# Two copies of x in four-sequence blocks, and later pairs loaded two at a time

## The chip, the cores and the metric

The kernel runs on the eight NeuronCores of one Trainium2 chip, one program on all of them, each core with its own sixteen of the 128 input sequences. No core talks to another. The time is device time of the slowest core, in microseconds (us); a run's number is one such time, and the kernel's is the median of several runs. A core has five engines with queues of their own: TensorE (PE in the rows; its weight loads are PEld), VectorE (DVE), ScalarE (ACT), GpSimd (POOL) and SyncE (SP). Here SyncE issues every transfer between DRAM and the on-chip memory SBUF, on one queue that sixteen DMA engines serve.

## What is computed

Cut to what matters, with the weights' names shortened:

```python
# x: (128, 250, 256)
xp = x.reshape(B, T // 2, 2, C)                                  # T // 2 = 125 rows, C = 256
h = layernorm(einsum('btkc,ock->bto', xp, conv_w) + conv_b) * ln1_g + ln1_b
h = layernorm(gelu(h + mean(xp, axis=2))) * ln2_g + ln2_b        # the audio front end
n = layernorm(h)                                                 # attention, one head, causal
h = h + softmax(mask(n @ qk @ n.T / 16)) @ n @ ov
n = layernorm(h)                                                 # feed-forward, 8-bit activations, ternary weights
gate, up = silu(quant(n) @ tern(w_gate).T), quant(n) @ tern(w_up).T
out = h + quant(gate * up) @ tern(w_down).T
```

Every sequence is independent of the others; `w_gate`, `w_up` and `w_down` are 1 MB each, and their mean absolute value has to be known before they can be made ternary.

## The kernel before

A core's sixteen sequences are eight pairs, 0 to 7. A step of the program is a stage and a number: `conv:6` is the convolution of pair 6, `make_gate:13` the gate product of sequence 13. Four long tables at the top of the file write out, engine by engine, the order in which the steps stand; each engine takes its steps strictly in that order and waits on semaphores for what a step needs, so a step that waits holds everything behind it on its engine.

x comes in twice. `xT` has channels on the partitions (for `conv` on TensorE, line 928), `x_sb` has the 125 rows on the partitions (for the skip path: `skip_sum` on GpSimd, line 381, adds the two halves of a row pair). A pair of either is 500 KB. SyncE issues the loads in the order of the tuple `LOADS` with no wait between them (lines 305 to 321), then the stores of the results, each behind the last step of its pair. `conv:p` waits for the semaphore `loaded_xTp`, `skip_sum:p` for `loaded_xp`, `attn_hi` on ScalarE (line 521) for `qk` and `ov`, `weight_abs` on ScalarE for the three `w_raw`. Both halves of pair 0 of `xT` come as loads of their own (`first_xT0`, `first_xT1`, line 317). An `x_sb` load is two transfers, rows 0 to 111 and rows 112 to 124 (`ROWS`). In DRAM, `x_rows` is (125, 16 sequences, 512) and `x_turned` is (128, 16, 4, 125), both float32: one pair's piece of a row is 4,096 bytes of 32,768, and one pair's piece of a partition of `x_turned` 4,000 bytes of 32,000.

The steps around which the prediction turns, in their order on each engine:

- GpSimd: `skip_sum:1 skip_shift:1 rstd_2:0 ... skip_sum:2 skip_shift:2 var_eps_1:2 rstd_1:2 var_eps_a:0 skip_sum:3 rstd_a:0 rstd_2:1 rstd_1:3 skip_sum:4 attn_lo:1 center_2:3 attn_lo:0 rstd_2:2 ... shift_2:3`. `rstd` steps are line 369, `attn_lo` steps line 403.
- ScalarE: `gelu:0 attn_hi:1 attn_hi:0 gelu_sum:2 gelu_sum:3 square_2:2 ...`, later `... square_2:7 weight_abs:0 norm_2:6 copy_aT:0`.
- VectorE: `... center_2:1` (line 672; it needs `gelu_sum:3`) `stats_1:6 add_skip:4 ... moments_1:3 shift_a:0` (line 695; it needs `rstd_a:0`) `... hT_lo:0 ... scale_1:9`.
- TensorE: `conv:4 turn_h:0 conv:5 make_aT:0 make_scores:0 conv:6 weight_total:0 turn_h:1 conv:7 ...`. `make_aT` (line 948) needs `attn_lo:0` and `hT_lo:0`; `make_scores:0` (line 978) needs `copy_aT:0`, and its PSUM bank is free after `scale_1:9`; `conv:6` needs `xT6`.

## Time and profile before

| | us |
|---|---|
| three runs | 169.98, 170.93, 170.98; median 170.93 |
| profiled execution, slowest core (7) | span 176.1 |
| cores 0 to 5 of the same execution | spans 167.1 to 170.8 |
| core 6 | span 175.7 |

The profiled execution is one execution of its own. Its time is the span of its slowest core, 176.1 us, counted from that core's first instruction to its last; the profile gives no time around the span. Cores 6 and 7 had a mean granted TensorE clock of 0.81 and 0.82 in it, the others 0.94 to 0.97, so those two are longer there than any of the runs. Of the core with the longest span, 7, the page says: PE busy 154.9 us (88%), DVE 134.0 (76%), POOL 124.3 (71%), ACT 113.5 (64%). A row of instructions names the line of the kernel, what is written and read, how many, and in brackets how long the engine sat idle before it and what ended that. "issue" there stands for a wait whose end the profile ties to nothing else.

### The profile page before, as it was taken

Reading aid. Unit: us, or ns where it says so; the run is one execution under the profiler, and the core shown is the slowest. Engines: PE = TensorE matmul, PEld = TensorE weight load, DVE = VectorE, ACT = ScalarE, POOL = GpSimd, SP = SyncE. Lnnn points to the kernel's source line nnn. Section 1 sums busy time; section 2 is a strip of 40 time slices with the busy share of each in tenths; the row PEclk is TensorE's granted clock in tenths of the full one; section 3 lists DMA queues with packets and bytes.
Section 4 is the critical chain, followed back from the end, with each engine's and each line's share of the span. In section 5 each row is a group of like instructions: output and inputs, shape, how many; then the busy total and the mean of one; then the engine's idle time right before and its main releaser. Section 6 shows DMA issues by size and latency. Waiting matters only on the chain.

```text
span 176.1 us, 3140 instructions; the slowest of 8 cores (167.1 to 176.1 us)
## 1 busy us (share of the span) xinstructions
PE 154.9 (88%) x910; PEld 129.3 (73%) x910; DVE 134.0 (76%) x368; ACT 113.5 (64%) x220; POOL 124.3 (71%) x215
## 2 busy tenths in 40 slices
PE   6379566797579988989998999999999999999992
PEld 5258445685567877969895798787989777777892
DVE  0020898479859988699789998969989988868962
ACT  2000102572897894968888798977988887885760
POOL 3002497449998989998899977876658859678550
PEclk9999999578655888888888888888888888888887
DMA  4989999999992000000000000000010200110114
GB/s 86 197 204 246 238 224 258 234 333 405 229 231 84 3 0 6 0 0 0 4 0 0 0 6 2 0 0 4 2 58 0 62 2 0 58 56 6 58 42 134
DMA packets 5370, 15.28 MB, mean 87 GB/s; under 512 B 797, under 2 KB 1431, under 8 KB 4970
## 3 DMA queue, kind: packets, MB, share of 16 engines
q1 hardware_dynamic: 5354, 15.09, 33.4%
q8 instruction: 7, 0.11, 0.3%
q14 instruction: 9, 0.07, 0.1%
HBM read 13.04 MB, written 2.05 MB: 86 GB/s over the span
## 4 chain that ended last, share of the span: by engine, by line
PE 60%; DMA 12%; POOL 10%; SPq 9%; issue 5%; ACT 1%; DVE 1%; POOLq 0%; DVEq 0%
DMA x_sb<-in_x_rows 12%; PE ring L948 10%; PE ring L1043 10%; PE up_ps L1013 9%; PE gate_ps L1013 8%; PE ring L928 6%; PE ring L978 5%; PE ring L1034 5%; SPq L321 4%; POOL rstd L369 3%; PE ring L995 3%; SPq L314 2%; POOL attn_lo L403 2%; PE ring L1004 1%; SPq L301 1%
## 5 line engine op out<-in xcount | busy, mean ns | idle before, releaser
L928 PE MATMUL ring<-conv_sb,xT 128*125 128x256 f32 x128 | 38.3, 455 | 10.3 <-DMA xT<-in_x_turned 6.9
L928 PEld LDWEIGHTS ring<-conv_sb,xT 128*125 128x125 f32 x128 | 27.8, 228 | 16.6 <-DMA xT<-in_x_turned 7.8
L381 POOL TENSOR_TENSOR x_sb<-x_sb 125x512 f32<-125x512 f32 x8 | 11.2, 1396 | 21.6 <-DMA x_sb<-in_x_rows 21.5
L835 DVE TENSOR_TENSOR u<-u,up_ps 125x1024 f32<-125x1024 f32 x16 | 19.4, 1212 | 4.3 <-PE up_ps L1013 4.3
L577 ACT ACTIVATE u<-gate_ps,step_gate 125x1024 f32<-125x1024 f32 x16 | 17.8, 1114 | 4.9 <-PE gate_ps L1013 4.7
L369 POOL TENSOR_TENSOR rstd<-var_eps,neg_half 125x2 f32<-125x2 f32 x24 | 19.1, 799 | 1.0 <-DVE var_eps L682 0.4
L1013 PE MATMUL gate_ps<-w_tern,qT 128*125 128x512 bf16 x64 | 19.6, 437 | 0.0
L1013 PE MATMUL up_ps<-w_tern,qT 128*125 128x512 bf16 x64 | 19.6, 437 | 0.0
L840 DVE TENSOR_REDUCE u_max<-u 125x1 f32<-125x1024 f32 x16 | 19.3, 1204 | 0.1
L1043 PE MATMUL ring<-w_tern,uT 128*125 128x256 bf16 x128 | 19.3, 306 | 0.0
L1043 PEld LDWEIGHTS ring<-w_tern,uT 128*125 128x125 bf16 x128 | 17.0, 157 | 1.3
L443 POOL TENSOR_SCALAR u<-u,u_scale 125x1024 f32<-125x1024 f32 x15 | 16.8, 1121 | 0.4
L478 ACT ACTIVATE rows<-rows 125x512 f32<-125x512 f32 x3 | 1.9, 633 | 19.9 <-DVE rows L729 19.9
L584 ACT ACTIVATE uT<-ring 128x1000 bf16<-128x1000 int16 x11 | 11.0, 1004 | 3.1 <-PE ring L1034 1.9
L437 POOL TENSOR_SCALAR n<-n,q_scale 125x256 f32<-125x256 f32 x16 | 9.7, 611 | 4.6 <-DVE q_scale L820 4.3
L1013 PEld LDWEIGHTS up_ps<-w_tern,qT 128*125 128x125 bf16 x64 | 9.3, 157 | 4.0
L454 POOL TENSOR_TENSOR rows<-ffn,rows 125x256 f32<-125x256 f32 x11 | 8.0, 727 | 5.9 <-ACT ffn L593 5.8
L1013 PEld LDWEIGHTS gate_ps<-w_tern,qT 128*125 128x125 bf16 x64 | 9.1, 157 | 3.9
L978 PE MATMUL ring<-hT,aT 128*125 128x125 f32 x64 | 10.7, 323 | 1.4 <-ACT aT L534 1.4
L1034 PEld LDWEIGHTS ring<-ident_b,u 125*128 125x128 bf16 x128 | 9.6, 108 | 2.9 <-issue 1.7
L948 PE MATMUL ring<-hT_hi,attn_lo 128*128 128x250 f32 x32 | 8.2, 342 | 3.9 <-POOL attn_lo L403 2.2
L978 PEld LDWEIGHTS ring<-hT,aT 128*125 128x125 f32 x64 | 9.9, 233 | 2.2 <-ACT aT L534 1.9
(133 smaller groups left out, 418.2 us busy)
## 6 DMA issues: line engine op xcount, KB each, us to landing
x_sb<-in_x_rows SPq DMA_DIRECT2D x8, 448.0 KB
xT<-in_x_turned SPq DMA_DIRECT2D x7, 500.0 KB, 15.9
out_rows<-rows SPq DMA_DIRECT2D x7, 224.0 KB
w_raw<-in_w_gate SPq DMA_DIRECT2D x1, 1024.0 KB, 23.4
w_raw<-in_w_up SPq DMA_DIRECT2D x1, 1024.0 KB, 25.3
w_raw<-in_w_down SPq DMA_DIRECT2D x1, 1024.0 KB, 27.4
conv_sb<-in_conv_w SPq DMA_DIRECT2D x2, 256.0 KB, 5.8
vec<-in_vectors SPq DMA_DIRECT2D x2, 256.0 KB, 12.0
```

The costliest lines, as they stand in the source:

```text
L369: pool.tensor_tensor(rstd[k][0:T, pair(p)], var_eps[k][0:T, pair(p)], neg_half[0:T, :], ALU.pow).then_inc(signal(f"rstd_{k}", p), 1)
L381: pool.tensor_tensor(x_sb[0:T, pair(p), 0:C], x_sb[0:T, pair(p), 0:C], x_sb[0:T, pair(p), C:2 * C], ALU.add).then_inc(signal("skip_sum", p ...
L443: pool.tensor_scalar(values, values, u_scale[0:T, i:i + 1], ROUNDER, ALU.mult, ALU.add).then_inc(signal("u_round", i), 1)
L577: act.activation(u[0:T, i % UBUFS, :], gate_ps[0:T, :], ACT.Silu, scale=step_gate[0:T, i:i + 1]).then_inc(signal("silu", i), 1)
L835: dve.tensor_tensor(u[0:T, i % UBUFS, :], u[0:T, i % UBUFS, :], up_ps[0:T, :], ALU.mult).then_inc(signal("times_up", i), 1)
L840: dve.tensor_reduce(u_max[0:T, i:i + 1], u[0:T, i % UBUFS, :], AX_X, ALU.max, apply_absolute_value=True).then_inc(signal("u_max", i), 1)
L928: pe.matmul(dst, xT[:, PAIR * p + n, j, :], conv_sb[:, j, :], start=(j == 0), stop=False)
L948: last = pe.matmul(dst, lhsT_of(lhsT, d), rhs_of(rhs, d), start=(k == 0 and d == 0), stop=(k == len(passes) - 1 and d == CC - 1))
L978: last = pe.matmul(dst[0:T, n * T:(n + 1) * T], aT[:, p % 2, e, n * T:(n + 1) * T], hT[:, p % 2, e, n * T:(n + 1) * T], start=(e == 0), st ...
L1013: last = pe.matmul(dst[0:T, hh * FH:(hh + 1) * FH], qT[:, (i // PAIR) % 2, c * PAIR + i % PAIR, 0:T], wT[:, c, hh * FH:(hh + 1) * FH], sta ...
L1034: last = pe.transpose(bf16_bank(dst, FC)[:, j, 0:T], rounded(u[0:T, i % UBUFS, j * P:(j + 1) * P]), ident_b[0:T, 0:T])
L1043: last = pe.matmul(dst[0:T, 0:C], uT[:, i % 2, j, 0:T], wdT[:, j, :], start=(j == 0), stop=(j == FC - 1))
```

## The change

The host lays `x_rows` out as four blocks (125, 4 sequences, 512) and `x_turned` as four blocks (128, 4 sequences, 4, 125), each block contiguous. Pairs 0 and 1 are still loaded one at a time out of block 0 (pieces of 4,096 bytes of 8,192, and 4,000 of 8,000). From pair 2 on a load brings a whole block: `xT2` is pairs 2 and 3, `xT4` pairs 4 and 5, `xT6` pairs 6 and 7, and so `x2`, `x4`, `x6`; `x3`, `x5`, `x7`, `xT3`, `xT5` and `xT7` are gone. `loaded_x` gives the odd pairs their partner's semaphore. No step of a compute engine moves.

```diff
--- before.py
+++ after.py
@@ -120,8 +120,8 @@
 ENGINE_OF = {step: name for name, steps in ORDERS.items() for step in steps}
 
 
-LOADS = ("conv_w0", "first_xT0", "conv_w1", "first_xT1", "bias", "xT1", "x0", "ln1", "xT2", "x1", "ln2", "xT3", "x2",
-         "qk", "ov", "xT4", "x3", "xT5", "x4", "w_raw0", "w_raw1", "w_raw2", "xT6", "x5", "xT7", "x6", "x7")
+LOADS = ("conv_w0", "first_xT0", "conv_w1", "first_xT1", "bias", "xT1", "x0", "ln1", "xT2", "x1", "ln2", "x2",
+         "qk", "ov", "xT4", "x4", "w_raw0", "w_raw1", "w_raw2", "xT6", "x6")
 
 
 LAST_READER = {
@@ -142,7 +142,10 @@
 
 
 def build_audio_tower(nc, x_rows, x_turned, conv_w, vectors, qk, ov, w_gate, w_up, w_down, out):
-    T, NSEQ, C2 = x_rows.shape
+    QUADS, T, C2 = x_rows.shape
+    C2 //= 2 * PAIR
+    PAIRS = 2 * QUADS
+    NSEQ = PAIR * PAIRS
     C = C2 // 2
     CC = C // P
     KC = 2 * CC
@@ -150,9 +153,8 @@
     FC = F // P
     FH = 512
     TS = T + T % 2
-    PAIRS = NSEQ // PAIR
     ATT_SCALE = float(C) ** -0.5
-    assert T <= P and C == 2 * P and F == 2 * FH and PAIR * C == FH and NSEQ % PAIR == 0
+    assert T <= P and C == 2 * P and F == 2 * FH and PAIR * C == FH
 
     ROWS = [(0, 112), (112, T)]
 
@@ -276,6 +278,12 @@
         def rounded(values):
 
             return values.bitcast(BF16).rearrange("p (c two) -> p c two", two=2)[:, :, 0]
+
+        def loaded_x(name, p):
+            return loaded[f"{name}{p if p < 2 else p - p % 2}"]
+
+        def both_pairs(p):
+            return slice(PAIR * p, PAIR * p + 2 * PAIR)
 
         def pair(p):
             return slice(PAIR * p, PAIR * p + PAIR)
@@ -311,14 +319,22 @@
                                  ).then_inc(loaded[name], 16)
                 elif name.startswith("xT"):
                     p = int(name[len("xT"):])
-                    sp.dma_start(xT[:, pair(p), :, :], x_turned[:, pair(p), :, :]).then_inc(loaded[name], 16)
+                    seqs = pair(p) if p < 2 else both_pairs(p)
+                    sp.dma_start(xT[:, seqs, :, :].rearrange("p n j t -> p (n j t)"),
+                                 x_turned[p // 2, :, :] if p >= 2 else x_turned[0, :, PAIR * KC * T:2 * PAIR * KC * T]
+                                 ).then_inc(loaded[name], 16)
                 elif name.startswith("first_xT"):
                     n = int(name[len("first_xT"):])
-                    sp.dma_start(xT[:, n, :, :], x_turned[:, n, :, :]).then_inc(loaded[name], 16)
+                    sp.dma_start(xT[:, n, :, :].rearrange("p j t -> p (j t)"),
+                                 x_turned[0, :, n * KC * T:(n + 1) * KC * T]).then_inc(loaded[name], 16)
                 else:
                     p = int(name[len("x"):])
                     for r0, r1 in ROWS:
-                        sp.dma_start(x_sb[r0:r1, pair(p), :], x_rows[r0:r1, pair(p), :]).then_inc(loaded[name], 16)
+                        seqs = pair(p) if p < 2 else both_pairs(p)
+                        src = x_rows[p // 2, r0:r1, :] if p >= 2 else x_rows[0, r0:r1, p * PAIR * 2 * C:
+                                                                             (p + 1) * PAIR * 2 * C]
+                        sp.dma_start(x_sb[r0:r1, seqs, :].rearrange("p n c -> p (n c)"), src
+                                     ).then_inc(loaded[name], 16)
 
             for name in LOADS:
                 load(name)
@@ -377,7 +393,7 @@
                                    ALU.mult).then_inc(signal("shift_2", p), 1)
 
             def skip_sum(p):
-                pool.wait_ge(loaded[f"x{p}"], X_LOADED)
+                pool.wait_ge(loaded_x("x", p), X_LOADED)
                 pool.tensor_tensor(x_sb[0:T, pair(p), 0:C], x_sb[0:T, pair(p), 0:C], x_sb[0:T, pair(p), C:2 * C],
                                    ALU.add).then_inc(signal("skip_sum", p), 1)
 
@@ -921,7 +937,7 @@
                 bank = take_bank("conv", p)
                 for n in range(PAIR):
                     dst = bank[0:T, n * C:(n + 1) * C]
-                    pe.wait_ge(loaded[f"xT{p}" if p else f"first_xT{n}"], 16)
+                    pe.wait_ge(loaded_x("xT", p) if p else loaded[f"first_xT{n}"], 16)
                     for j in range(KC):
                         if j % (KC // 2) == 0:
                             pe.wait_ge(loaded[f"conv_w{j // (KC // 2)}"], 16)
@@ -1082,8 +1098,8 @@
         mine = x[core * own:(core + 1) * own]
         given = dict(
             shared,
-            x_rows=mine.reshape(own, t, 2 * c).transpose(1, 0, 2),
-            x_turned=mine.reshape(own, t, 2, cc, P).transpose(4, 0, 2, 3, 1).reshape(P, own, 2 * cc, t))
+            x_rows=mine.reshape(own // 4, 4, t, 2 * c).transpose(0, 2, 1, 3).reshape(own // 4, t, -1),
+            x_turned=mine.reshape(own // 4, 4, t, 2, cc, P).transpose(0, 5, 1, 3, 4, 2).reshape(own // 4, P, -1))
         maps.append({f"in_{name}": np.ascontiguousarray(a) for name, a in given.items()})
 
     nc = bacc.Bacc("TRN2", target_bir_lowering=False, num_devices=CORES)
```

On SyncE's queue, from the load of `ln1` (the first row in both) on, there stood before:

```order
L301 DMA vec<-in_vectors 128x512
L314 DMA xT<-in_x_turned 128x1000
L321 DMA x_sb<-in_x_rows 112x1024
L321 DMA x_sb<-in_x_rows 13x1024
L301 DMA vec<-in_vectors 128x512
L314 DMA xT<-in_x_turned 128x1000
L321 DMA x_sb<-in_x_rows 112x1024
L321 DMA x_sb<-in_x_rows 13x1024
L305 DMA qk_sb<-in_qk 128x512
L307 DMA ov_sb<-in_ov 128x512
L314 DMA xT<-in_x_turned 128x1000
L321 DMA x_sb<-in_x_rows 112x1024
```

and now:

```order
L309 DMA vec<-in_vectors 128x512
L323 DMA xT<-in_x_turned 128x2000
L336 DMA x_sb<-in_x_rows 112x1024
L336 DMA x_sb<-in_x_rows 13x1024
L309 DMA vec<-in_vectors 128x512
L336 DMA x_sb<-in_x_rows 112x2048
L336 DMA x_sb<-in_x_rows 13x2048
L313 DMA qk_sb<-in_qk 128x512
L315 DMA ov_sb<-in_ov 128x512
L323 DMA xT<-in_x_turned 128x2000
L336 DMA x_sb<-in_x_rows 112x2048
L336 DMA x_sb<-in_x_rows 13x2048
```

`x1` now stands behind a transfer of both pairs 2 and 3; pair 3 of both copies has moved ahead of `qk` and `ov`; after `ov` come both pairs 4 and 5 of each copy and then the weights, so that pair 5 of `x_sb` has moved ahead of the weights, and pair 7 of `xT` into the transfer for which `conv:6` waits.

On GpSimd, from `skip_sum:3` on, there stood before:

```order
L381 TENSOR_TENSOR x_sb<-x_sb 125x2x256 [waits loaded_x3]
L369 TENSOR_TENSOR rstda<-var_epsa,neg_half 125x2 [waits var_eps_a_on_gpsimd]
L369 TENSOR_TENSOR rstd<-var_eps,neg_half 125x2 [waits var_eps_2_on_vector]
L369 TENSOR_TENSOR rstd<-var_eps,neg_half 125x2 [waits var_eps_1_on_vector]
L381 TENSOR_TENSOR x_sb<-x_sb 125x2x256 [waits loaded_x4]
```

and now:

```order
L397 TENSOR_TENSOR x_sb<-x_sb 125x2x256 [waits loaded_x2]
L385 TENSOR_TENSOR rstda<-var_epsa,neg_half 125x2 [waits var_eps_a_on_gpsimd]
L385 TENSOR_TENSOR rstd<-var_eps,neg_half 125x2 [waits var_eps_2_on_vector]
L385 TENSOR_TENSOR rstd<-var_eps,neg_half 125x2 [waits var_eps_1_on_vector]
L397 TENSOR_TENSOR x_sb<-x_sb 125x2x256 [waits loaded_x4]
```

The steps are the same; `skip_sum:3`, the first row, waits for the load for which `skip_sum:2` has waited already.

## Rows read from the trace of the kernel before

**Rows 1.** Spans and clocks of the cores: span, mean granted clock.
```profile
core 0: 167.1 us, clock 0.969
...
core 3: 170.8 us, clock 0.940
...
core 7: 176.1 us, clock 0.819
```

**Rows 2.** Core 3, TensorE in order of time: start us, us, instruction [idle before].
```profile
50.53 2.04 PE L978 MATMUL ring<-hT,aT 128*125 128x125 f32 x8 [1.93 <-ACT aT L534]
54.40 3.75 PE L928 MATMUL ring<-conv_sb,xT 128*125 128x256 f32 x8 [1.83 <-issue]
```

**Rows 3.** Core 0, TensorE in order of time, the start of conv:6.
```profile
51.22 3.73 PE L928 MATMUL ring<-conv_sb,xT 128*125 128x256 f32 x8 [1.15 <-issue]
```

**Rows 4.** Core 3, busy time by stage: from:to, length, busy us (instructions), clock, DMA share, GB/s.
```profile
54.40:170.80 116.40, 105.67 (x766) 87.77 (x766) 105.02 (x281) 94.17 (x186) 95.51 (x167) 0.96 0.07 21
```

**Rows 5.** Core 3, DMA issues by SyncE in order of time: start us, us.
```profile
4.75 0.88 SPq L301 DMA_DIRECT2D vec<-in_vectors  x1
...
16.42 0.64 SPq L314 DMA_DIRECT2D xT<-in_x_turned  x1
...
20.73 0.39 SPq L310 DMA_DIRECT2D w_raw<-in_w_gate  x1
...
21.94 1.26 SPq L310 DMA_DIRECT2D w_raw<-in_w_down  x1
23.25 1.27 SPq L314 DMA_DIRECT2D xT<-in_x_turned  x1
```

**Rows 6.** Core 3, the same five loads: KB each, us from issue to landing.
```profile
vec<-in_vectors SPq DMA_DIRECT2D x1, 256.0 KB, 12.6
...
xT<-in_x_turned SPq DMA_DIRECT2D x1, 500.0 KB, 17.1
...
w_raw<-in_w_gate SPq DMA_DIRECT2D x1, 1024.0 KB, 23.2
...
w_raw<-in_w_down SPq DMA_DIRECT2D x1, 1024.0 KB, 30.3
xT<-in_x_turned SPq DMA_DIRECT2D x1, 500.0 KB, 31.1
```

**Rows 7.** Core 3, busy time by stage, 13 to 44 us; last column GB/s.
```profile
13.00:36.00 23.00, 16.93 (x69) 13.71 (x68) 13.95 (x44) 4.30 (x12) 11.43 (x14) 0.93 1.04 244
36.00:44.00 8.00, 8.00 (x34) 6.83 (x33) 5.57 (x15) 4.06 (x10) 5.52 (x6) 0.79 1.00 361
```

**Rows 8.** Core 7, busy time by stage, 36 to 44 us.
```profile
36.00:44.00 8.00, 6.92 (x30) 5.63 (x29) 7.83 (x23) 4.08 (x11) 5.38 (x7) 0.81 1.00 381
```

**Rows 9.** Core 3, VectorE in order of time: center_2:1 and shift_a:0.
```profile
33.43 0.17 DVE L672 TENSOR_SCALAR neg_mean<-y_sum 125x2 f32<-125x2 f32 x1 [2.92 <-ACT rows L484]
...
38.43 0.16 DVE L695 SCALAR_TENSOR_TENSOR shifta<-mva,rstda 125x2 f32<-125x2 f32 x1 [3.17 <-POOL rstda L369]
```

**Rows 10.** Core 3, busy time from shift_a:0 to make_scores:0; third busy time is DVE.
```profile
38.40:50.50 12.10, 7.79 (x42) 6.56 (x40) 12.03 (x33) 8.13 (x19) 9.85 (x13) 0.92 1.01 310
```

**Rows 11.** Core 3, ScalarE in order of time: attn_hi:1.
```profile
31.45 0.62 ACT L521 CAST attn_hi<-ov_sb 128x512 fp32r<-128x512 f32 x1 [9.62 <-DMA ov_sb<-in_ov]
```

**Rows 12.** Core 3, GpSimd in order of time: skip_sum:1, 3, 4, rstd_a:0, attn_lo:0.
```profile
22.17 1.26 POOL L381 TENSOR_TENSOR x_sb<-x_sb 125x512 f32<-125x512 f32 x1 [1.97 <-DMA x_sb<-in_x_rows]
...
36.40 1.26 POOL L381 TENSOR_TENSOR x_sb<-x_sb 125x512 f32<-125x512 f32 x1 [4.60 <-DMA x_sb<-in_x_rows]
37.62 0.70 POOL L369 TENSOR_TENSOR rstda<-var_epsa,neg_half 125x2 f32<-125x2 f32 x1
...
41.71 1.61 POOL L381 TENSOR_TENSOR x_sb<-x_sb 125x512 f32<-125x512 f32 x1 [2.08 <-DMA x_sb<-in_x_rows]
...
45.61 1.26 POOL L403 TENSOR_TENSOR attn_lo<-qk_sb,attn_hi 128x512 fp32r<-128x512 f32 x1
```

## The prediction

> **What bounds the kernel now.** I read the spans of the cores first, then TensorE in order of time on core 3, then backwards the engines and loads that it waits for. The profiled execution took 176.1 us on core 7 at a clock of 0.82; core 3 is the longest of those at 0.94 or more, with 170.8 us [rows 1]. That is 0.1 us from the median of the runs, 170.93, so the sum is made for core 3, and its result is read as the time of a run.
>
> The kernel has two stretches, and `conv:6` parts them. On core 3 it starts at 54.40 us and the core ends 116.4 us later [rows 1, 2]; on core 0 it starts at 51.22 and the core ends 115.9 us later [rows 1, 3]. Two cores whose `conv:6` starts 3.2 us apart have the same rest within 0.5 us. In that rest PE is busy for 105.67 of 116.40 us, DVE for 105.02, and the DMA engines for 7% [rows 4]: no load bounds it. What a change of the loads is worth is therefore how much earlier `conv:6` can start.
>
> `conv:6` starts at the later of two events. One is the landing of `xT6`: issued at 23.25, 31.1 us to landing, 54.35 [rows 5, 6]; that one decides, as `make_scores:0` is over at 52.57 and PE sits idle for 1.83 us [rows 2]. The other is `make_scores:0`, and it hangs on VectorE: from `shift_a:0` at 38.43 to `make_scores:0` at 50.53, DVE is busy for 12.03 of 12.10 us [rows 9, 10]. `shift_a:0` was 3.17 us late because GpSimd's `skip_sum:3` sat 4.60 us waiting for `x3` [rows 9, 12], and before that DVE sat 2.92 us for `gelu_sum`, which stood on ScalarE behind `attn_hi:1`, which waited for `ov` until 31.45 [rows 9, 11]. Everything ahead of `conv:6` waits for loads somewhere.
>
> **How fast loads land.** The load of `ln1` lands at 4.75 + 12.6 = 17.35, that of `xT4` at 16.42 + 17.1 = 33.52 [rows 5, 6]. Between them land five 500 KB pieces of x (0.512 MB each) and `ln2`, `qk`, `ov` (0.262 MB each), 3.35 MB in 16.2 us: 207 GB/s. The DMA engines move 244 GB/s in that stretch and are busy all of it; in the next one, which is mostly the weights, they are just as busy and move 361 [rows 7], on core 7 381 [rows 8]. So a full set of DMA engines moves x in half rows at two thirds of the rate of contiguous 1 MB tensors with 8,192-byte rows. The new blocks are just such tensors: 1,000 KB, contiguous, rows of 8,192 and 8,000 bytes. A landing waits for the slowest of the sixteen engines, hence 207 against 244, a factor of 0.85.
>
> **The price of a block.** The trace of before has no block of x, so its landing rate is bounded by its nearest rows. From below: 207 GB/s, the old pieces; nearer, the weights' own landings on core 3, 20.73 + 23.2 = 43.93 for the first and 21.94 + 30.3 = 52.24 for the third [rows 5, 6], 2.10 MB in 8.31 us, 252 GB/s, with old pieces of `xT6` and `x5` already beside them. From above: 361, no landing slower than the flow. 361 x 0.85 is 307, 381 x 0.85 is 324; I take 320, nearer the upper of the two since no strided piece runs beside the weights any more.
>
> The Trainium skill, in HBM Reference, Specifications, gives each of two cores that share a stack about 358 GB/s when both stream; the 361 and 381 of this trace are a little above it. As an estimate from that figure, 358 x 0.85 = 304 would put `xT6` at 50.8 and the end by TensorE at 167.2, where 320 gives 165.8 below.
>
> **The change, part by part, on core 3.** Up to `ln1` the queue brings the same bytes in the same order; the pieces of pairs 0 and 1 keep their size and lie 8 KB apart instead of 32, which nothing in the trace prices, and I leave 17.35 as it is (a shift of 0.5 us either way would pass through to the end). Then, at 320 for blocks and weights and 207 for the rest:
>
> - `xT2` 1.024 MB, 3.2 us: 20.55. `conv:3` no longer waits for a load of its own.
> - `x1` 2.5 us: 23.0, against 22.17 [rows 12]. `skip_sum:1` is 0.8 us later and all of GpSimd and VectorE behind it; DVE's 2.92 us wait for `gelu_sum` covers it.
> - `ln2` 1.3, `x2` 3.2: 27.5. This brings pair 3 too, so the 4.60 us wait of `skip_sum:3` goes.
> - `qk` and `ov` 2.5: 30.0, against 31.45. `gelu_sum` and `center_2:1` come 1.45 us earlier; had these two loads not sped up, the bytes of `x3` ahead of them would have delayed everything on ScalarE.
> - `xT4` 33.2, `x4` 36.4: `skip_sum:4` starts there instead of 41.71, and `attn_lo:0`, which ended at 46.87, 5.16 us after it [rows 12], at 41.6. That is 5.3 us earlier and hides behind VectorE's 4.6 (next).
> - three weights, 3.15 MB, 9.8 us: 46.2. `xT6` 49.4, `x6` 52.6.
>
> VectorE: `shift_a:0` loses its wait of 3.17 and the 1.45, 38.43 to 33.8. What could be late next is `rstd_a:0`: GpSimd has been free since 36.40 - 4.60 = 31.80, and `skip_sum:3` and `rstd_a:0` take 1.26 and 0.70 [rows 12], 33.76, just in time. `make_scores:0` starts at 33.8 + 12.1 = 45.9 and ends 2.0 us later at 47.9. `xT6` at 49.4 still decides: `conv:6` is 5.0 us earlier.
>
> The nine DMA issues that go are worth nothing: SyncE is well ahead of the landings throughout (`xT6` is issued 31 us before it lands).
>
> **Sum.** By TensorE 49.4 + 116.4 = 165.8. VectorE, nearly as busy in the rest as TensorE, comes 4.6 us earlier, 170.8 - 4.6 = 166.2. I forecast **166.0 us**, 2.9% under 170.93. The other cores, whose `conv:6` came earlier, gain less: on core 0 49.4 + 115.9 is 165.3, so core 3 stays the one that counts.
>
> **Rivals.**
>
> *The blocks load no faster than the pieces (slower).* `conv:6` then waits for 1.024 MB more than before, `x5` and pair 7 of `xT`: at 207 GB/s 4.9 us, and the time is 175.8. At the 252 of the weights' landings on core 3, `xT6` lands at 17.35 + 6.3 + 8.27 MB / 252 = 56.4, and the time is 172.9. The point from which it decides is 17.35 + 6.3 + 8.27 / r = 54.35, r = 269 GB/s. For it: the trace shows 361 only with weights in flight, and never a block of x, so neither size nor contiguity is shown to be the reason. Against it: core 7 has 381 in that stretch, and a strip of the same form in DRAM should flow the same. Chance 0.12, for all above 172.6.
>
> The Trainium skill, in DMA: Bandwidth & Descriptors, Why small descriptors are slow (HBM only), puts the fixed cost of a packet at about 3 cycles beside one cycle per 32 bytes. By that a 4,096-byte row pays 2% and an 8,192-byte row 1%, so longer rows alone would leave the rate where it is, which is this rival.
>
> The step from 244 to 361 [rows 7] is far more than 1%: by the trace it has another reason than a row's fixed cost.
>
> *The rate rises, but VectorE keeps the time.* If `ov` lands no earlier than 31.45 (the bytes of `x3` ahead of it eat what the blocks give) and the 0.8 us of `x1` are not covered, `shift_a:0` gains only 3.17 - 0.8 = 2.4, and the end is 168.4. For it: DVE is busy for 105 of the last 116 us [rows 4], and a late VectorE is not made up. Against it: the 2.92 us wait of DVE. Chance 0.17, for 167.5 to 169.2.
>
> *Loads cease to matter.* At 361 GB/s `xT6` lands at 46.5, `ov` at 29.3, `make_scores:0` is over at 47.3 and releases `conv:6`: 163.8. Chance 0.13, for below 164.5.
>
> *Nearly no change*, landing rates of 255 to 280 or the slowest core of eight being hit by something else than `xT6`: 0.13, for 169.2 to 172.6.
>
> **How the numbers follow.** The forecast's own band, 164.5 to 167.5, has 0.45. Within 1% (169.2 to 172.6, about what runs of this kernel can tell from no change; the three shown spread over 0.6%) has 0.13, above it 0.12, below it the rest, 0.75. The range 162.5 to 171.5 leaves out the slower rival, the upper end of "no change" and a little below 162.5: 0.17 in all.
>
> **What would show it.** In the changed profile: 320 GB/s or more between 18 and 45 us where 244 stood; no wait of `skip_sum:3` for a load; `attn_hi:1` at about 30; `shift_a:0` at 34 and 12 us of busy VectorE behind it; `conv:6` at 48 to 50, and 116 us from there to the end. The prediction is wrong if GB/s stays near 244 in that stretch, if `conv:6` starts early but the rest grows past 117 us, or if the stretch before 17 us moves.

## The result, and the profile after

The changed kernel takes **173.89 us** (median; 172.05 to 174.87), the kernel before 170.91 beside it: a ratio of 1.0157, 95% interval 1.0099 to 1.0214. It is 1.6% slower, where 166.0 us was forecast. An execution in which the cores of a die show a granted clock near 0.82 takes some 7 us longer with any kernel here, so times below are of the other executions, and from the traces of `e1_blocks_128rows` and `e4_layout_alone`, which are of such ones, only starts and rates are read.

The page of the changed kernel (core 2), its length and the GB/s in 40 slices of 4.3 us:

```profile
span 172.6 us, 3131 instructions; the slowest of 8 cores (170.2 to 172.6 us)
...
GB/s 90 201 225 271 227 225 228 246 224 330 385 236 127 15 0 2 4 2 0 0 0 4 0 0 0 6 2 0 0 4 61 0 59 6 0 59 63 59 23 157
```

From the third slice to the ninth, 9 to 39 us, it reads 224 to 271. The forecast had 320 or more from 18 to 45 us, and only the tenth and the eleventh slice, 39 to 47 us, have it. Core 3 by stage (from:to, length, busy time of PE, PEld, DVE, ACT, POOL, clock, DMA share, GB/s):

```profile
13.00:36.00 23.00, 14.05 (x60) 11.48 (x58) 14.48 (x41) 3.63 (x11) 13.16 (x16) 0.85 1.03 247
36.00:44.00 8.00, 7.16 (x27) 6.06 (x28) 5.77 (x20) 3.42 (x8) 3.68 (x4) 0.69 1.00 303
...
40.00:45.00 5.00, 5.00 (x26) 4.43 (x25) 1.94 (x6) 1.77 (x6) 2.81 (x4) 0.91 1.01 394
...
55.44:172.10 116.66, 105.89 (x766) 87.96 (x766) 103.60 (x275) 92.93 (x184) 94.11 (x165) 0.95 0.07 20
```

247 GB/s against 244 [rows 7]: blocks of 1 MB in contiguous rows of 8,192 and 8,000 bytes arrive no faster than pieces of half rows did. From 36 to 44 us it is 303 against 361 [rows 7], but the fast part, in which the weights move, has only come later: 394 from 40 to 45 us. The last row is the rest after `conv:6`, 116.66 us against 116.40 [rows 4]; this part did not move. Core 3's loads of the first block of `xT` (pairs 2 and 3) and of the last (6 and 7), issue and then KB and us to landing:

```profile
7.44 2.23 SPq L323 DMA_DIRECT2D xT<-in_x_turned  x1
...
18.38 1.28 SPq L323 DMA_DIRECT2D xT<-in_x_turned  x1
```

```profile
xT<-in_x_turned SPq DMA_DIRECT2D x1, 1000.0 KB, 12.8
...
xT<-in_x_turned SPq DMA_DIRECT2D x1, 1000.0 KB, 37.0
```

They land at 20.24 and 55.38 us. Between them come 8.54 MB (x1 0.51; x2, xT4, x4 and xT6 1.024 each; three weights 3.15; `ln2`, `qk`, `ov` 0.79) in 35.1 us: **243 GB/s**. TensorE in order of time, core 3's `conv:4`, `make_scores:0` and `conv:6`, and core 2's `conv:6`:

```profile
36.84 3.75 PE L944 MATMUL ring<-conv_sb,xT 128*125 128x256 f32 x8 [7.21 <-issue]
...
50.73 1.76 PE L994 MATMUL ring<-hT,aT 128*125 128x125 f32 x8 [2.24 <-DVE rows L736]
55.44 2.90 PE L944 MATMUL ring<-conv_sb,xT 128*125 128x256 f32 x6 [2.94 <-issue]
```

```profile
56.41 2.04 PE L944 MATMUL ring<-conv_sb,xT 128*125 128x256 f32 x4 [3.75 <-issue]
```

`conv:6` starts as `xT6` lands, 2.94 us after TensorE was free, and at 55.44 where it was 54.40 before [rows 2]; core 0 has 55.42 where it had 51.22 [rows 3], and the eight cores lie at 53.7 to 56.4, where they lay at 50.9 to 54.4. On core 3 GpSimd's `skip_sum:2`, `skip_sum:3` and `skip_sum:4`:

```profile
29.98 1.26 POOL L397 TENSOR_TENSOR x_sb<-x_sb 125x512 f32<-125x512 f32 x1 [3.20 <-DMA x_sb<-in_x_rows]
...
33.63 1.26 POOL L397 TENSOR_TENSOR x_sb<-x_sb 125x512 f32<-125x512 f32 x1
...
42.15 1.27 POOL L397 TENSOR_TENSOR x_sb<-x_sb 125x512 f32<-125x512 f32 x1 [3.80 <-DMA x_sb<-in_x_rows]
```

The wait of `skip_sum:3` is gone as forecast [rows 12], and part of it stands one step earlier, at the load that now brings pair 3 too. VectorE on core 3, `shift_a:0` and the two waits behind it:

```profile
36.52 0.12 DVE L711 SCALAR_TENSOR_TENSOR shifta<-mva,rstda 125x2 f32<-125x2 f32 x1
...
42.81 0.43 DVE L678 BATCH_NORM_STATS2 stats<-ring 125x6 f32<-125x256 f32 x1 [1.50 <-PE ring L947]
...
45.15 1.50 DVE L789 TENSOR_TENSOR hT_lo<-hT,hT_hi 128x500 fp32r<-128x500 f32 x1 [1.71 <-ACT hT_hi L544]
```

`shift_a:0` is 1.9 us earlier than before [rows 9], but from it to `make_scores:0` pass 14.2 us instead of 12.1 [rows 10]. `conv:4` waited 7.21 us for a block that carries pair 5 as well and started at 36.84, all of TensorE's list came later, and VectorE waited for it. In the kernel before, on core 3, `conv:4` was:

```profile
33.65 3.75 PE L928 MATMUL ring<-conv_sb,xT 128*125 128x256 f32 x8 [4.64 <-issue]
```

`make_scores:0` starts at 50.73, where it was 50.53 [rows 2].

### The profile page after: what moved, and what is told of

It reads as the page before. It is cut to its first block, busy times and chain, and to the rows that moved or that the text cites. A ratio compares the mean times of both kernels' runs of the same rounds, so it can differ in the third digit from the quotient of the medians.

```text
span 172.6 us, 3131 instructions; the slowest of 8 cores (170.2 to 172.6 us)
## 1 busy us (share of the span) xinstructions
PE 141.0 (82%) x910; PEld 117.0 (68%) x910; DVE 134.3 (78%) x368; ACT 111.5 (65%) x220; POOL 124.0 (72%) x215
## 4 chain that ended last, share of the span: by engine, by line
PE 47%; DVE 14%; issue 13%; DMA 8%; POOL 6%; SPq 6%; ACT 4%; DVEq 0%; ACTq 0%; POOLq 0%
PE ring L964 9%; DMA vec<-in_vectors 8%; PE ring L944 7%; PE ring L1059 7%; PE up_ps L1029 6%; PE gate_ps L1029 6%; PE ring L994 4%; PE ring L1050 3%; POOL rstd L385 2%; SPq L336 2%; DVE stats L678 2%; SPq L323 2%; PE ring L1011 2%; DVE u_max L856 1%; PE ring L955 1%
## 5 line engine op out<-in xcount | busy, mean ns | idle before, releaser
L944 PE MATMUL ring<-conv_sb,xT 128*125 128x256 f32 x128 | 38.3, 455 | 15.2 <-issue 12.1
L459 POOL TENSOR_SCALAR u<-u,u_scale 125x1024 f32<-125x1024 f32 x15 | 16.9, 1130 | 0.4
L1029 PE MATMUL up_ps<-w_tern,qT 128*125 128x512 bf16 x64 | 16.5, 380 | 0.4 <-issue 0.4
L1059 PE MATMUL ring<-w_tern,uT 128*125 128x256 bf16 x128 | 16.6, 273 | 0.1
L1029 PE MATMUL gate_ps<-w_tern,qT 128*125 128x512 bf16 x64 | 16.5, 380 | 0.0
L1059 PEld LDWEIGHTS ring<-w_tern,uT 128*125 128x125 bf16 x128 | 14.2, 137 | 1.6 <-issue 0.6
L994 PE MATMUL ring<-hT,aT 128*125 128x125 f32 x64 | 9.1, 289 | 3.1 <-DVE rows L736 2.2
L994 PEld LDWEIGHTS ring<-hT,aT 128*125 128x125 f32 x64 | 8.2, 198 | 4.0 <-ACT aT L550 3.6
L1050 PEld LDWEIGHTS ring<-ident_b,u 125*128 125x128 bf16 x128 | 8.1, 98 | 3.7 <-issue 1.7
L427 POOL TENSOR_TENSOR hT_lo<-hT,hT_hi 128x500 fp32r<-128x500 f32 x7 | 9.2, 1317 | 1.8 <-ACT hT_hi L544 1.0
L947 PE MATMUL ring<-bias_rows,bias_ones 128*125 128x256 f32 x16 | 8.3, 520 | 2.6 <-DVE bias_rows L630 2.6
L678 DVE BATCH_NORM_STATS2 stats<-ring 125x6 f32<-125x256 f32 x16 | 6.4, 419 | 5.1 <-PE ring L947 5.1
```

The lines of the kernel that those rows point to most:

```text
L459: pool.tensor_scalar(values, values, u_scale[0:T, i:i + 1], ROUNDER, ALU.mult, ALU.add).then_inc(signal("u_round", i), 1)
L944: pe.matmul(dst, xT[:, PAIR * p + n, j, :], conv_sb[:, j, :], start=(j == 0), stop=False)
L994: last = pe.matmul(dst[0:T, n * T:(n + 1) * T], aT[:, p % 2, e, n * T:(n + 1) * T], hT[:, p % 2, e, n * T:(n + 1) * T], start=(e == 0), st ...
L1029: last = pe.matmul(dst[0:T, hh * FH:(hh + 1) * FH], qT[:, (i // PAIR) % 2, c * PAIR + i % PAIR, 0:T], wT[:, c, hh * FH:(hh + 1) * FH], sta ...
L1050: last = pe.transpose(bf16_bank(dst, FC)[:, j, 0:T], rounded(u[0:T, i % UBUFS, j * P:(j + 1) * P]), ident_b[0:T, 0:T])
L1059: last = pe.matmul(dst[0:T, 0:C], uT[:, i % 2, j, 0:T], wdT[:, j, :], start=(j == 0), stop=(j == FC - 1))
```

## The experiments

The theory after the result: the rate of x is set by how its rows are split over the partitions. Every load of `x_sb` is two transfers, rows 0 to 111 and 112 to 124; the weights, which ran at 361, are one transfer of 128 rows. The rivals: the place of x in DRAM, the size and order of the loads, and (from the second set on) the loads of the vectors.

### Layout alone, loads alone

`e4_layout_alone` has the new layout in DRAM and the old loads:

```diff
+        src = x_rows[p // 2, r0:r1, (p % 2) * PAIR * 2 * C:(p % 2 + 1) * PAIR * 2 * C]
+        sp.dma_start(x_sb[r0:r1, pair(p), :].rearrange("p n c -> p (n c)"), src)
```

> The DRAM layout of the change, loaded pair by pair in the order of the kernel before (rows of 4,096 and 4,000 bytes, 8 KB apart). Theory A: 240 to 250 GB/s as before and 170 to 172 us: the layout does nothing. A third theory, C, that the distance of 32 KB between pieces slowed the old loads: 260 to 300 GB/s and 167 to 170 us. If the layout itself were what made the changed kernel slower: 172 to 174.

`e5_merged_alone` has the old layout and the new loads:

```diff
-         "qk", "ov", "xT4", "x3", "xT5", "x4", "w_raw0", "w_raw1", "w_raw2", "xT6", "x5", "xT7", "x6", "x7")
+         "qk", "ov", "xT4", "x4", "w_raw0", "w_raw1", "w_raw2", "xT6", "x6")
...
+        sp.dma_start(x_sb[r0:r1, brought(p), :], x_rows[r0:r1, brought(p), :])
```

> The DRAM layout of the kernel before, with the loads merged and ordered as in the change (rows of 8,192 and 8,000 bytes, 32 KB apart). If the order and the size of the loads are what made the change slower, and the layout does nothing: conv:6 at 54 to 56 us, 172 to 174 us, as the change. If the new layout cost something of its own: 170 to 171.5. If contiguous blocks gave something: 174 to 177.

Core 3 of e4, two stages and `conv:6`, and then core 3 of e5, one stage, and core 0's `conv:6`:

```profile
13.00:36.00 23.00, 20.05 (x78) 16.36 (x77) 14.09 (x44) 4.30 (x12) 12.88 (x15) 0.80 1.04 240
36.00:44.00 8.00, 6.29 (x27) 4.87 (x25) 7.07 (x16) 5.08 (x15) 6.83 (x8) 0.81 1.01 345
...
50.56 2.88 PE L941 MATMUL ring<-conv_sb,xT 128*125 128x256 f32 x8
```

```profile
13.00:36.00 23.00, 14.88 (x65) 12.44 (x66) 14.55 (x42) 3.67 (x11) 13.46 (x16) 0.93 1.02 252
...
56.15 3.42 PE L934 MATMUL ring<-conv_sb,xT 128*125 128x256 f32 x8 [3.83 <-issue]
```

e4 took 169.9 us in one execution; in its trace `conv:6` starts without a wait on six of the eight cores, and after 0.34 and 0.90 us on two. e5 took 173.25 to 175.02 in three, as the change. The layout does not raise the rate (240 against 244), and with one execution a gain of 1 us or less cannot be told from none; the loads of two pairs hold the whole slowdown, from either layout.

### The order of the late loads

`e7_late_halves_back` is the change with pairs 4, 5, 6 and 7 of `x_sb` or `xT` alone where the old order had something between them:

```diff
-         "qk", "ov", "xT4", "x4", "w_raw0", "w_raw1", "w_raw2", "xT6", "x6")
+         "qk", "ov", "xT4", "x4", "w_raw0", "w_raw1", "w_raw2", "xT6", "x5", "xT7", "x6")
+ALONE = {"xT": (1, 6, 7), "x": (0, 1, 4, 5)}
```

> The changed kernel with the last two merged loads that stand in the way of conv:6 taken apart again: xT6 is pair 6 alone, x4 is pair 4 alone, and pair 5 of x_sb and pair 7 of xT come behind xT6. xT2, x2, xT4 and the last x_sb block stay merged, the layout stays. If the bytes ahead of xT6 are what made the change slower: conv:6 back at 51 to 53, 1.024 MB less ahead of it, and 170 to 171.5 us. If merging as such (long transfers, late semaphores of both pairs) or the layout does it: 173 or more.

171.78 and 171.90 us, just above the 171.5 expected at most. Core 3's `conv:6`:

```profile
51.42 3.26 PE L947 MATMUL ring<-conv_sb,xT 128*125 128x256 f32 x8 [0.22 <-issue]
```

The 2.94 us are gone: x5 and pair 7 of `xT` ahead of `conv:6`, 1.024 MB, made that wait. About 1 us to the kernel before is left, and no load holds `conv:6` any more: `make_scores:0` comes at 49.89 on core 3 and 51.64 on core 0, where before core 0 had 48.05. Pair 3 still travels ahead of `qk` and `ov` here; that this delays it was not tried by itself. Part of the 1 us can be the chip: e5, e7 and e1_again ran on one on which the cores of the kernel before, at a granted clock of 0.9 or more, span 168.4 us on the mean, against 167.5 to 167.9 on the others.

### The row split

`e2_pairs_128rows` is the kernel before, with x padded by the host to 128 rows and one transfer for each load of `x_sb` ("whole rows" below); `e1_blocks_128rows` and, with more executions, `e1_again` do the same to the change (the three padded rows are not read):

```diff
+    X_ROWS = [(0, P)]
...
-                    for r0, r1 in ROWS:
+                    for r0, r1 in X_ROWS:
...
+            x_rows=to_full(mine.reshape(own, t, 2 * c).transpose(1, 0, 2), 0),
```

> The kernel before (old layout, pair by pair, its own order of loads), with x_rows padded to 128 rows, one transfer per x_sb load. Theory A: 330 to 380 GB/s between 13 and 36 us with rows of 4,096 bytes 32 KB apart, so that neither blocks nor contiguity are needed; conv:6 at 46 to 48, time 162 to 166. Theory B: 240 to 250 GB/s, time 170.5 to 172.

> The changed kernel, with x_rows padded by the host from 125 to 128 rows (three rows of zeros that no step reads), so that each x_sb load is one transfer of 128 rows instead of 112 and 13. Theory A, the row split: a 112-row and a 13-row transfer spread over the sixteen DMA engines so that their writes get into each other's way, and everything beside them slows down too. Then the bytes between 13 and 36 us rise from about 245 to 330 to 380 GB/s, xT6 lands near 46, conv:6 starts at 47 to 49 and the time is 163 to 167. Theory B, the place of x in DRAM: x flows slowly whatever the shape of the transfer. Then 240 to 250 GB/s stay, the 2.4% more bytes of x_sb cost under 1 us, and the time is 173 to 175.

> The same kernel as e1_blocks_128rows (the change, with x_rows padded to 128 rows), in more rounds. In its first profile conv:6 started at 48.2 to 50.2 us and the cores were at a clock of 0.82 for the rest. At a clock of 0.92 or more conv:6 + 116 gives a slowest core of 166.2, that is 167 to 169 us with what lies around the span. Theory A holds if it is faster than both kernels; if the rest of the kernel grows by what conv:6 gains, it stays at 170 to 171.

`e3_weights_112rows` goes the other way: the kernel before, with the weights, same bytes and addresses, as 112 and 16 rows:

```diff
+    W_ROWS = [(0, 112), (112, P)]
...
+                    for r0, r1 in W_ROWS:
+                        sp.dma_start(w_raw[t][r0:r1, :], src[r0:r1, :]).then_inc(loaded[name], 16)
```

> The kernel before, with each 1 MB weight loaded as rows 0 to 111 and rows 112 to 127 instead of 128 rows at once; same DRAM addresses, same 8,192-byte rows. Theory A: the stretch 36 to 44 us falls from 361 to 382 to about 250 to 290 GB/s, the third weight and xT6 land 3 to 5 us later and the time is 173 to 176. Theory B: 360 to 380 GB/s stay and the time is 170 to 172.

Core 3 of e2 (one stage, `conv:6`), of e1_again (one stage, `conv:6`) and of e3 (one stage, `conv:6`):

```profile
13.00:36.00 23.00, 18.50 (x75) 15.21 (x75) 15.37 (x44) 4.31 (x12) 13.41 (x17) 0.94 1.00 285
...
50.34 3.49 PE L930 MATMUL ring<-conv_sb,xT 128*125 128x256 f32 x8
```

```profile
13.00:36.00 23.00, 16.99 (x69) 14.22 (x68) 14.54 (x48) 4.40 (x13) 14.12 (x17) 0.80 1.00 283
...
50.11 3.62 PE L946 MATMUL ring<-conv_sb,xT 128*125 128x256 f32 x8
```

```profile
36.00:44.00 8.00, 5.13 (x27) 4.04 (x25) 6.69 (x16) 4.67 (x13) 6.81 (x8) 1.00 1.03 244
...
56.65 3.75 PE L930 MATMUL ring<-conv_sb,xT 128*125 128x256 f32 x8 [5.47 <-issue]
```

Taking the split from x gives 285 and 283 where 244 and 247 stood; giving it to the weights takes 361 down to 244, and the DMA engines are full in all three (shares of 1.00 to 1.03).

The 283 is a mean of two unlike parts. `ln2` is one of three loads that read one row of DRAM into all 128 partitions (below, The vectors); on core 3 of e1_again it is issued at 9.30 and lands 16.0 us later, at 25.3. Core 3 up to 25 us and behind, in e1_again and in e12, which has whole rows and no such load:

```profile
13.00:25.00 12.00, 12.00 (x52) 10.23 (x51) 6.27 (x20) 0.63 (x1) 6.08 (x7) 0.86 0.99 235
25.00:33.00 8.00, 2.38 (x12) 1.82 (x11) 5.27 (x18) 2.10 (x7) 5.37 (x9) 0.81 1.02 335
```

```profile
13.00:25.00 12.00, 12.00 (x52) 10.24 (x52) 10.11 (x28) 0.63 (x1) 9.02 (x10) 0.86 1.01 324
25.00:33.00 8.00, 6.21 (x21) 4.82 (x20) 7.77 (x24) 5.69 (x15) 6.88 (x10) 0.68 1.01 339
```

The change itself has 243 and 259 there, and e11, with the split and without such loads, 246 and 256. So on this core, up to 25 us, either of the two alone holds the flow at 235 to 250 (e2 has 250 there); behind that it is the split.

e3 took 177.63 us, one execution, where 173 to 176 was expected. e2 is at 0.9955 of the kernel before (0.9931 to 0.998), e1_again at 169.63 to 170.32 us, about 4 under the change: with whole rows the change costs next to nothing. But it gains next to nothing either: 330 to 380 GB/s and times of 162 to 167 us were expected of e1 and e2, and only the direction of the rate came. `conv:6` starts at 48.6 to 51.1 on the cores of the two, without a wait for a load and right behind `make_scores:0`, which waits for VectorE: VectorE's chain now sets it, the forecast's second rival.

### The loads by themselves

`e6_loads_alone` and `e8_loads_reversed` run the loads alone, one form after the other, each waited for by SyncE before the next.

> Loads alone, no computation: eight stages on SyncE, each waited for before the next is issued, about 4 MB each: (1) 128 rows of 8,192 bytes, four blocks; (2) rows 0 to 111 of them; (3) rows 112 to 124 of them; (4) 112 and 13 rows, contiguous blocks, as the change loads x_sb; (5) 112 and 13 rows of 4,096 bytes 32 KB apart, as the kernel before; (6) 128 rows of 4,096 bytes 32 KB apart; (7) 128 rows of 8,000 bytes, contiguous, as xT; (8) two halves of 64 rows of 8,192 bytes. Theory A (what counts is how a transfer's rows fall on the DMA engines and partitions): stages 1, 6 and 7 flow at 330 to 400 GB/s, 4 and 5 at 220 to 270 alike, 2 below 320, 3 below 130, 8 at about half of stage 1. Theory B (DRAM side): stages 1, 4 and 7 alike and fast, 5 and 6 slow, 8 as stage 1. The output is not the reference's.

> Loads only, no arithmetic; the output is not the reference's. In the earlier run of loads alone the first stage (four loads of 128 rows of 8,192 B) took 17.1 us on core 3 for 4.19 MB, 245 GB/s, where later 128-row stages reached 276 and 316. Now the order is turned: (1) two 64-row halves, (2) pairs as 112 + 13 rows, (3) 128 rows of 8,192 B, (4) blocks as 112 + 13 rows, (5) turned x, 128 rows of 8,000 B, (6) pairs of 128 rows, (7) 128 rows of 8,192 B again, (8) eight loads of one 2,048 B row of DRAM into 128 partitions, (9) the same bytes from 128 different rows. Theory A (the row split sets the rate): stages 3 and 7 take 12.5 to 15.5 us each (270 to 335 GB/s), stages 2 and 4 stay at 19 to 22 us, stage 1 at 20 to 23. Rival B (rows of 8,192 B are slow by themselves, however many): stages 3 and 7 take 16.5 to 18 us again. Rival C (whatever comes first is slow): stage 1 is slower than the 21.7 us that it took as the last, by 3 us or more, and stage 3 is fast. For the shared row: if one row read 128 times is slow, stage 8 (2.1 MB in all) takes at least 1.5 times as long as stage 9.

Core 0 of e8, SyncE's issues in order of time (start us, us; a stage lasts until the next one starts). L50 two halves of 64 rows, L34 pairs as 112 + 13 rows, L22 128 rows of 8,192 bytes, L28 the change's blocks as 112 + 13, L44 turned x, L39 pairs of 128 rows, L22 again, L55 one row of DRAM into 128 partitions, L61 the same bytes from 128 rows, L75 the store:

```profile
0.73 5.14 SPq L50 DMA_DIRECT2D x_sb<-in_x_full  x8
22.16 7.08 SPq L34 DMA_DIRECT2D x_sb<-in_x_rows  x16
41.10 2.09 SPq L22 DMA_DIRECT2D x_sb<-in_x_full  x4
55.00 3.56 SPq L28 DMA_DIRECT2D x_sb<-in_x_blocks  x8
75.56 2.03 SPq L44 DMA_DIRECT2D xT<-in_x_turned  x4
88.35 4.43 SPq L39 DMA_DIRECT2D x_sb<-in_x_full_rows  x8
102.84 1.91 SPq L22 DMA_DIRECT2D x_sb<-in_x_full  x4
116.83 8.85 SPq L55 DMA_DIRECT2D xT<-in_vectors  x8
141.26 3.93 SPq L61 DMA_DIRECT2D xT<-in_copies  x8
150.53 2.88 SPq L75 DMA_DIRECT2D out_rows<-x_sb  x2
```

The same 4.19 MB take 13.90 and 13.99 us as 128 rows (302 and 300 GB/s, the last landing counted in) and 21.43 as two halves (196). Blocks as 112 + 13 rows, 4.10 MB, take 20.56 (199), pairs so split 18.94 (216), pairs of 128 rows 14.49 for 4.19 MB (289). The turned x, blocks of 128 rows of 8,000 bytes, takes 12.79 for 4.10 MB: 320, the forecast's price. So on this core contiguity and row length are worth 4%, whole rows a third to a half. Over the eight cores the 4% is no difference (12.8 to 16.9 us with 8,192 bytes, 13.5 to 15.8 with 4,096), while no split form takes less than 18.5. And 2.10 MB of one shared row take 24.43 us (86 GB/s) against 9.27 from rows of their own (226).

The Trainium skill, DMA: Bandwidth & Descriptors, Rules for kernel authors, advises against two transfers to disjoint partition halves and for one of 128 partitions, since both halves use the same engines. The trace agrees: 21.43 us against 13.90.

In e6 the four loads of 128 rows of 8,192 bytes came first and took 17.1 us (core 3; issues of this stage, of rows 0 to 111 alone, and of rows 112 to 124 alone):

```profile
0.74 2.60 SPq L22 DMA_DIRECT2D x_sb<-in_x_full  x4
17.88 3.14 SPq L27 DMA_DIRECT2D x_sb<-in_x_full  x4
35.15 1.69 SPq L32 DMA_DIRECT2D x_sb<-in_x_full  x4
```

That is 3 us more than twice later in e8 on this core, while the two halves took 21.8 as the last stage of e6 and 22.1 as the first of e8. Why the first stage was slow there stays open; the 330 GB/s or more expected of it, and of the other stages of 128 rows, did not come. One more number of e6 bears on the theory: rows 0 to 111 alone, 3.67 MB, took 17.27 us (213 GB/s; 213 to 249 over the cores). So the larger of the two transfers is slow without the smaller beside it. The stage came second, though, and whatever slowed the first may have reached into it.

### The vectors

Three loads (`bias`, `ln1`, `ln2`) read one row of DRAM into 128 partitions, all in the first 12 us of the queue. `e9_pairs_128rows_vectors` (timed as `e9_again`), `e10_vectors_alone`, `e11_change_vectors` and `e12_change_128rows_vectors` take them from 128 copies that the host lays out, the first with whole rows of x, the second without, the third with the change, the fourth with the change and whole rows:

```diff
-                    sp.dma_start(vec[:, k0:k1, :],
-                                 bass.AP(vectors.tensor, vectors.offset + k0 * C, [[0, P], [1, (k1 - k0) * C]])
-                                 ).then_inc(loaded[name], 16)
+                    sp.dma_start(vec[:, k0:k1, :], vectors[:, k0:k1, :]).then_inc(loaded[name], 16)
...
+            L0_tok_conv_b, L0_tok_ln1_g, L0_tok_ln1_b, L0_tok_ln2_g, L0_tok_ln2_b)]).reshape(1, 5, c).repeat(P, 0),
```

> The kernel before with x padded to 128 rows, and the vectors (bias, both norms' gains and offsets) copied by the host into 128 rows of DRAM, so that no load reads one row 128 times. With 128 rows alone core 0 moved 120 GB/s between 5 and 10 us, while the vectors were on their way, and VectorE stood 5.96 us until 17.77 us for the first norm's vectors. Theory A with the shared rows as the next limit: 5 to 10 us runs at 200 GB/s or more, VectorE's first norm starts at 13 to 16 us, conv:6 at 46 to 49 us instead of 48.6 to 50.9, time 166.5 to 168.5. Rival: VectorE then waits for blocks of x and keeps its pace, time 169.0 to 170.0 as with 128 rows alone.

> The kernel before with the copied vectors alone, x still as 112 + 13 rows. If the shared rows cost by themselves: time 168 to 170. If the row split of x is what binds from 13 us on: 170 to 171, no difference, and the stretch from 13 to 36 us stays at 240 to 255 GB/s.

> The same kernel as e9 (pairs as before, x padded to 128 rows, vectors copied into 128 rows of DRAM), timed again. Its one undisturbed execution took 165.15 us and the profiled run of the copied vectors alone 165.77, against 169.98 to 170.98 of the kernel before. If both remedies together are what e9 showed: 165 to 166, a ratio near 0.967 to the kernel before. If the vectors alone hold all of it: within 0.4 us of e10's 165.8.

> The change with the vectors copied into 128 rows of DRAM, x still as 112 + 13 rows. Copying them took the stretch from 5 to 10 us from 116 to 149 GB/s to 250, that is 0.5 to 0.65 MB more by 10 us, worth 2.0 to 2.6 us at 250 GB/s. Theory (the second half of a load, ahead of the sixth pair's, costs at the rate of the row split): conv:6 still waits for pair 6 of xT, and starts 2 to 2.6 us earlier than in the change, at 51.1 to 54.4 us on the cores; time 169 to 172, 4 to 6 above the kernel before with copied vectors (165.8). Rival (it was the late opening alone that made the order of the loads bind): conv:6 starts at 45 to 48 without a wait for xT, time 165.5 to 167.

> The change with both remedies: 128 rows in every load of x and copied vectors. If the change costs nothing once x arrives at the full rate: the same time as e9, 165 to 166, and conv:6 at 45 to 47 without a wait. If loads of two pairs cost by their order even then (conv:4 waits for both pairs of a load, the weights come later): 1 to 3 us more than e9.

Core 0 between 5 and 10 us, in the kernel before and in e10:

```profile
5.00:10.00 5.00, 3.78 (x8) 2.48 (x8) 0.00 (x0) 0.00 (x0) 0.00 (x0) 1.00 0.78 116
```

```profile
5.00:10.00 5.00, 3.44 (x8) 2.43 (x8) 1.00 (x3) 0.00 (x0) 0.00 (x0) 1.00 0.99 250
```

Over the cores it is 116 to 177 against 248 to 282: the shared rows roughly halved the flow while they were on their way, and what waits for them is the start of VectorE's chain. Core 0's first step with `ln1`, in e2 and in e9_again:

```profile
17.77 0.96 DVE L623 TENSOR_SCALAR vec<-vec 128x512 f32<-128x512 f32 x1 [5.96 <-DMA vec<-in_vectors]
```

```profile
13.57 0.88 DVE L621 TENSOR_SCALAR vec<-vec 128x512 f32<-128x512 f32 x1 [4.60 <-DMA vec<-in_vectors]
```

Core 3's `conv:6`, in e10, e11, e12 and e9_again, each in its own fence:

```profile
46.38 3.32 PE L926 MATMUL ring<-conv_sb,xT 128*125 128x256 f32 x8
```

```profile
53.21 3.75 PE L942 MATMUL ring<-conv_sb,xT 128*125 128x256 f32 x8 [2.56 <-issue]
```

```profile
45.29 3.36 PE L944 MATMUL ring<-conv_sb,xT 128*125 128x256 f32 x8
```

```profile
44.37 3.40 PE L928 MATMUL ring<-conv_sb,xT 128*125 128x256 f32 x8
```

And core 3 of e9_again from 13 to 36 us, at the end the GB/s:

```profile
13.00:36.00 23.00, 22.94 (x101) 19.46 (x99) 21.58 (x58) 8.45 (x23) 18.42 (x22) 0.88 1.00 330
```

That is 330 where e2 had 285; the end of it is in part the weights, the first of which lands at 33.8 here.

The times, in us, with the two layouts of loads side by side:

| vectors | rows of x_sb | loads as before | loads of the change |
|---|---|---|---|
| one shared row | 112 + 13 | 170.91 | 173.89 |
| one shared row | 128 | 169.3 to 170.0 (e2) | 169.6 to 170.3 (e1_again) |
| 128 copies | 112 + 13 | 165.77 and 167.06 (e10) | 170.64 (e11; 168.5 to 172.1) |
| 128 copies | 128 | **164.93** (e9_again) | **164.93** (e12) |

e9_again is at 0.9651 of the kernel before (0.9614 to 0.9688), e12 at 0.9655 (0.9601 to 0.9708), e11 at 0.9949 (0.991 to 0.9988). The change costs 3.0 us with the row split, and 3.6 to 4.9 once the opening is quick, where on all eight cores of e11 `conv:6` waits 1.0 to 2.8 us; the two times of e10 are too few to say that it is more. With whole rows it costs nothing. My expectations missed in size: e9 was to take 166.5 to 168.5 and e10 168 to 170 at best, and both came in lower. On core 0 the step with `ln1` is 4.2 us earlier in e9_again than in e2 and the time 4.8 less, so an earlier start of VectorE's chain passes through to the end; the stretch of e10 from 13 to 36 us, expected at 255 at most, showed 264 and 274 on cores 3 and 0. In e11 the time fell in the range expected, but seven of the eight cores started `conv:6` at 47.5 to 51.0, earlier than the 51.1 that I gave as the least.

## Why the prediction was wrong, by its own steps

**The step that failed is the price of a block**, 320 GB/s, against 243 measured from `xT2` to `xT6` on core 3. I compared x with the weights and saw two differences, contiguity and row length. There was a third, in the form of the loads of `x_sb`: 112 + 13 rows against 128. The diff left it as it was, and it holds the rate down: e4 (the layout, no gain), e2 (whole rows, 285) and e3 (split weights, 244) show that from both sides. Up to 25 us the load of `ln2` holds it down too, and the forecast priced it like a piece of x, at 207, where loads of that form ran at 86 alone (e8). With neither, the flow is 324 and 339 (e12): 320 is the rate of 128 rows, put on loads of which half are split. Alone on the queue, the blocks of `xT` moved at 320 and those of `x_sb` at 199 (e8); equal bytes of the two would make 245, an estimate from these two rates.

The upper bound came from rows whose destination differs from that of the `x_sb` blocks; the nearest row by destination was the old piece, at 207, the lower bound. The factor of 0.85 for landings did not carry over either: from 20.24 to 55.38 us core 3 moved 253 GB/s, and 243 landed, 0.96 of it.

The Trainium skill, SBUF — State Buffer, Door 1: The DMA port swizzle, says that the rate of a DMA hangs on how many of SBUF's 16 ports its partitions reach, a port serving two groups of four partitions 32 apart. By its map a half of 64 partitions reaches eight ports, and the trace agrees, with 196 GB/s for the halves against 302; rows 0 to 111 reach all 16, so the count alone does not explain their rate. By the Trainium skill, DMA: Bandwidth & Descriptors, The descriptor swizzle, each engine of a 128-partition transfer writes one port. By the Trainium skill, the same page, Why a DMA increments its semaphore by 16 and not by 1, a transfer of 112 rows goes to 16 engines; an estimate from it is seven rows each, which would cross port borders if they are dealt out in order. That the split costs rate is shown here; that the ports are the reason is not, as no run shows a port.

**What followed from that step.** `xT6` was to land at 49.4 and landed at 55.38; 8.54 MB at 243 instead of about 296 on the mean (20.55 to 49.4 us) makes 6.3 us, less the 0.3 by which `xT2` came early. `ov` was to come at 30.0 and came with `attn_hi:1` no earlier than before, about 31.9 us. `shift_a:0` was to come at 33.8 and came at 36.52.

**A step that was missing:** `conv:4`. Its load now carries pair 5 and lands at 36.8 instead of 33.6; TensorE's list behind it is late, and VectorE's 12.1 us became 14.2. I took the chain from `shift_a:0` as VectorE's own work, and it is that only as long as TensorE keeps ahead. Even at the 33.2 that the sum had for `xT4`, `conv:4` would have started only 0.45 us before its 33.65, with VectorE 4.6 us earlier.

**A term that was mis-sized:** a run lasts longer than its longest core, by 1.75 to 1.85 us in 23 executions of the kernel before. A run of 170.9 thus has a longest core of 169.1, and core 3 with 170.8 was slower than usual. The result of the sum should have had 1.8 us added.

**What held.** The end is `conv:6` plus 116 us: 116.66 on core 3, 116.2 on core 2. `xT2` was forecast at 20.55 and landed at 20.24. The wait of `skip_sum:3` went. And the first rival told what happened: blocks no faster than pieces, `conv:6` waiting for 1.024 MB more (x5 and pair 7 of `xT`), shown by e7, which takes those bytes back and loses the wait. At its 252 GB/s it had `xT6` at 56.4, against 53.7 to 56.4 on the cores, and 172.9 us, with the 1.8 added 174.7, against 173.89. Its chance of 0.12 was too low: what I set against it, core 7's 381, was again a rate of whole rows. The Trainium skill, DMA: Bandwidth & Descriptors, Why small descriptors are slow (HBM only), spoke for it with a cost per packet that is small beside 4,096 bytes, and the trace agrees, 289 against 302 in e8.

The second rival (VectorE keeps the time) is what whole rows bring: with x at 285 GB/s the time is 169.3 to 170.3, where its 168.4 with the 1.8 added is 170.2, and only the earlier start of VectorE by the copied vectors moves it on.

## What to carry to other kernels

Before a rate seen on one load is used for another, compare the two by their destination too, the partitions that a transfer writes, and not by the source alone; a padded transfer of 128 rows is worth far more than contiguous blocks in 112 + 13. Merging loads moves bytes ahead of whoever waits for the first half: price it at the rate that this form of load has shown, and find out which rate breaks even. A load that reads one row of DRAM into all partitions is small in bytes and can still be the dearest at the start of a kernel, where everything waits behind it.

## What the runs showed of the hardware that I had not expected

- Splitting the rows of a transfer costs a third of the flow while the DMA engines are shown as busy as before: 361 to 244 GB/s for the weights as 112 + 16 rows (busy shares 1.00 and 1.03), 302 to 196 for two halves of 64 (0.86 and 0.89).
- One row read into 128 partitions moves at 86 GB/s, the same bytes from 128 rows at 226; three such loads of 0.66 MB in all held the kernel's end back by 3.9 to 5.1 us (170.91 to 165.77 and 167.06; with whole rows 169.7 to 164.93).
- Rows of 4,096 bytes that lie 32 KB apart load as fast as contiguous rows of 8,192, within the spread over the cores, when the transfers have 128 rows (13.5 to 15.8 us against 12.8 to 16.9 for 4.19 MB).
